# Masking the MLP experts' inputs with a mask row spread by TensorE, in place of masked and transposed rows

## What was changed

TensorE spreads the column `first` (1 where expert 0 is chosen, now bf16) over all partitions: the stationary operand is that column broadcast to 128 x 128, the moving one the bf16 identity. It does so ahead of the second block instead of ahead of the fourth. VectorE then multiplies the high and the low part of the input with the mask out of PSUM; ScalarE's copy and the masked rows `xm` are gone. On VectorE the expert inputs now come ahead of the statistics of the MLP output (`y_stats`). GpSimd's program is unchanged.

```diff
-        first = sb("first", [P, NT], scope=late)
+        first = sb("first", [P, NT], BF16, late)
...
@@ -711,19 +710,17 @@
                 dve.wait_ge(gate_ps, c + 1)
                 V.tensor_copy(gsc[:], bank[1][:, 0:NT * 2].rearrange("p (i e) -> p i e", e=2)).then_inc(gate_read, 1)
                 dve.drain()
-                V.tensor_tensor(first[:], gsc[:, :, 0], gsc[:, :, 1], ALU.is_ge)
-                dve.drain()
                 if c:
                     dve.wait_ge(xe_ps, c)
-                for i in range(NT):
-                    last = V.tensor_scalar(xm[:, i], xns[:, NT * c + i], first[:, i:i + 1], 1.0, ALU.mult, ALU.mult)
-                last.then_inc(xm_done, 1)
-
-            def expert_low(c):
-                dve.wait_ge(e0_hi, c + 1)
+                V.tensor_tensor(first[:], gsc[:, :, 0], gsc[:, :, 1], ALU.is_ge).then_inc(first_done, 1)
+
+            def expert_input(c):
+
+                dve.wait_ge(xe_ps, c + 1)
                 if c:
                     dve.wait_ge(hid_ps, NMLP * HC * c)
-                V.tensor_tensor(xs_lo[1][:], bank[0][:], xs_hi[1][:].bitcast(F32), ALU.subtract).then_inc(e0_lo, 1)
+                V.tensor_tensor(xs_hi[1][:], bank[0][:], xs_hi[0][:].bitcast(F32), ALU.mult).then_inc(e0_hi, 1)
+                V.tensor_tensor(xs_lo[1][:], bank[0][:], xs_lo[0][:].bitcast(F32), ALU.mult).then_inc(e0_lo, 1)
                 dve.drain()
                 V.tensor_tensor(xs_lo[2][:], xs_lo[0][:].bitcast(F32), xs_lo[1][:].bitcast(F32),
                                 ALU.subtract).then_inc(e1_lo, 1)
@@ -735,11 +732,9 @@
                     V.tensor_tensor(b2_all[:, i], b2_sum[:], b2[:, 2], ALU.add)
                     V.tensor_copy(bo_all[:, i], bo[:])
 
-            def mlp_output(n, c):
+            def mlp_output(c):
                 dve.wait_ge(mlp_ps, c + 1)
                 V.tensor_tensor(y_sb[:, c], bank[7][:], b2_all[:].rearrange("p i d -> p (i d)"), ALU.add).then_inc(mlp_out, 1)
-                dve.drain()
-                y_stats(n, c)
 
             def feature_output(n, c):
                 dve.wait_ge(feat_ps, c + 1)
@@ -814,7 +809,7 @@
                                 ALU.subtract).then_inc(disp_lo, 1)
 
             choose(0)
-            expert_low(0)
+            expert_input(0)
             y_stats(ROWS_A[3], 3)
             rows(ROWS_A[3], 3)
             dve.wait_ge(late_in, LATE_IN)
@@ -823,16 +818,18 @@
             mlp_low(1)
 
             choose(1)
-            mlp_output(ROWS_B[0], 0)
-            expert_low(1)
+            mlp_output(0)
+            expert_input(1)
+            y_stats(ROWS_B[0], 0)
             rows(ROWS_B[0], 0)
             mlp_low(2)
             feature_low(0)
             weigh_values(0)
 
             choose(2)
-            mlp_output(ROWS_B[1], 1)
-            expert_low(2)
+            mlp_output(1)
+            expert_input(2)
+            y_stats(ROWS_B[1], 1)
             rows(ROWS_B[1], 1)
             feature_output(ROWS_C[0], 0)
             mlp_low(3)
...
@@ -1030,9 +1030,6 @@
 
             def mlp_hidden(c):
                 for k in range(NMLP * HC):
-                    if k == HC - 1:
-                        act.wait_ge(xe_ps, c + 1)
-                        A.copy(xs_hi[1][:], bank[0][:]).then_inc(e0_hi, 1)
                     act.wait_ge(hid_ps, NMLP * HC * c + k + 1)
                     A.activation(hid[:, k], bank[2 + k % 4][:], ACT.Relu, bias=b1[:, k:k + 1]).then_inc(hid_done, 1)
 
@@ -1392,9 +1389,13 @@
                         pe.wait_ge(e0_hi, c + 1)
                     if k == 2 * HC:
                         pe.wait_ge(e1_hi, c + 1)
-                    if k == HC - 1:
-                        pe.wait_ge(xm_done, c + 1)
-                        rows_transposed(lambda i: xm[:, i]).then_inc(xe_ps, 1)
+                    if k == 1:
+                        pe.wait_ge(xa_lo, c + 1)
+                        pe.wait_ge(first_done, c + 1)
+                        for i in range(NT):
+                            last = mm(bank[0][:, i * P:(i + 1) * P], first[:, i:i + 1].to_broadcast([P, P]), identb[:],
+                                      start=True, stop=True)
+                        last.then_inc(xe_ps, 1)
                     if k >= 4:
                         pe.wait_ge(hid_done, NMLP * HC * c + k - 3)
                     out, at = bank[2 + k % 4][:], slice(k % HC * P, (k % HC + 1) * P)
```

More of the change, by code:

```diff
@@ L156, in two_layers @@
         ws12_lo = sb("ws12_lo", [D, 2, SH], F32R, late)
-        xm = sb("xm", [P, NT, D], scope=late)
         xb_hi = sb("xb_hi", [P, S], F32R, late)
@@ L218, in two_layers @@
             "xa_ps", "xa_done", "xa_hi", "xa_lo", "xe_ps", "xb_ps", "xb_done", "xb_low", "xc_ps", "xc_done"))
-        gate_ps, xm_done, e0_hi, e0_lo, e1_hi, e1_lo = (sem(n) for n in (
-            "gate_ps", "xm_done", "e0_hi", "e0_lo", "e1_hi", "e1_lo"))
+        gate_ps, first_done, e0_hi, e0_lo, e1_hi, e1_lo = (sem(n) for n in (
+            "gate_ps", "first_done", "e0_hi", "e0_lo", "e1_hi", "e1_lo"))
         gate_read = sem("gate_read")
@@ L843, in _ @@
             choose(3)
-            mlp_output(ROWS_B[2], 2)
-            expert_low(3)
+            mlp_output(2)
+            expert_input(3)
+            y_stats(ROWS_B[2], 2)
             rows(ROWS_B[2], 2)
@@ L852, in _ @@
             dispatch(0)
-            mlp_output(ROWS_B[3], 3)
+            mlp_output(3)
+            dve.drain()
+            y_stats(ROWS_B[3], 3)
             expert_hidden(0, 0, 2)
```

## What the kernel has to compute

```python
def _L0_ffn_ref(x, gate_w, w1, b1, w2, b2, sw1, sb1, sw2, sb2):
    xf = x.reshape(-1, D)                       # x is the layer norm of the residual stream
    gate_scores = xf @ gate_w.T                 # two experts
    gate_probs = jax.nn.softmax(gate_scores, axis=-1)
    top1 = jnp.argmax(gate_probs, axis=-1)
    one_hot = jax.nn.one_hot(top1, N_ROUTING, dtype=xf.dtype)
    masked = xf[None, :, :] * one_hot.T[:, :, None]
    h = jax.nn.relu(jnp.einsum('end,edh->enh', masked, w1) + b1[:, None, :])
    expert_out = jnp.einsum('enh,ehd->end', h, w2) + b2[:, None, :]
    routing_output = expert_out.sum(axis=0)
    shared = jax.nn.relu(xf @ sw1 + sb1) @ sw2 + sb2
    return (routing_output + shared).reshape(B, S, D)
```

## The kernel as it stood

| | |
|---|---|
| time, median of 3 runs | 576.2 us (575.3 to 577.73) |
| the profiled execution | 576.53 us, span 574.7 us |
| granted TensorE clock, mean | 0.994 |
| TensorE matmul busy | 541.5 us (94%) |
| VectorE busy | 369.9 us (64%) |
| GpSimd busy | 346.1 us (60%) |
| ScalarE busy | 330.9 us (58%) |
| `xm` maskings, VectorE | 16 of 282 ns, from 374.3 to 450.9 us |
| their transposes, TensorE | 16, median 272 ns |

### Profiler output for the unedited kernel

How to read it: one execution, slowest core, us unless ns; L and a number is a source line. 1 busy time by engine, 2 the same in 40 slices (tenths; PEclk the granted TensorE clock), 3 DMA queues, 4 the chain that set the end, 5 groups by cost and what they waited for, 6 DMA issues and landing times.

```text
span 574.7 us, 10455 instructions
## 1 busy us (share of the span) xinstructions
PE 541.5 (94%) x3656; PEld 388.6 (68%) x3656; DVE 369.9 (64%) x993; ACT 330.9 (58%) x848; POOL 346.1 (60%) x469
## 2 busy tenths in 40 slices
PE   3689999999999999999999999999999999999996
PEld 2355576666666666576666666688878788879875
DVE  3547866778766658666568665268264648757744
ACT  2357676676676766676766667484554536362340
POOL 2566676577886687896668885133116474755613
PEclk9979999999999999999999999999999999999999
DMA  7441112332221211111111110000000000000001
GB/s 169 127 102 66 56 47 93 126 120 73 74 85 38 74 38 55 57 38 56 56 37 66 47 47 29 0 2 2 1 0 1 2 1 1 2 1 19 19 2 37
DMA packets 20084, 26.78 MB, mean 47 GB/s; under 512 B 3456, under 2 KB 10752, under 8 KB 19776
## 3 DMA queue, kind: packets, MB, share of 16 engines
q1 hardware_dynamic: 19840, 25.07, 13.4%
q10 hardware_dynamic: 192, 1.05, 0.8%
HBM read 8.28 MB, written 1.05 MB: 16 GB/s over the span
## 4 chain that ended last, share of the span: by engine, by line
PE 65%; POOL 12%; DVE 9%; DMA 4%; ACT 4%; issue 3%; DVEq 1%; SPq 0%; POOLq 0%
PE banks L1372 11%; PE banks L1172 10%; PE banks L1165 10%; PE banks L1220 9%; POOL probs L438 5%; DMA rope_s<-rope_b 4%; PE banks L1231 4%; POOL k_rot L430 2%; PE banks L1154 2%; DVE rope_b L624 2%; PE banks L1453 1%; PE banks L1455 1%; PE banks L1454 1%; PE banks L1481 1%; POOL q_rot L430 1%
## 5 line engine op out<-in xcount | busy, mean ns | idle before, releaser
L438 POOL TENSOR_SCALAR probs<-probs,recip 128x512 f32<-128x512 f32 (+3 forms) x256 | 133.4, 536 | 52.5 <-DVE recip L636 52.3
L938 ACT ACTIVATE probs<-banks,negmax 128x512 f32<-128x512 f32 (+3 forms) x256 | 132.3, 526 | 48.9 <-DVE negmax L630 47.4
L630 DVE TENSOR_REDUCE negmax<-banks 128x2 f32<-128x1024 f32 (+3 forms) x128 | 102.1, 818 | 52.9 <-PE banks L1165 52.7
L1172 PEld LDWEIGHTS banks<-ident,probs 128*128 128x128 f32 x640 | 69.6, 141 | 68.5 <-issue 37.6
L1172 PE MATMUL banks<-ident,probs 128*128 128x128 f32 x640 | 97.7, 284 | 5.8 <-POOL probs L438 3.7
L1165 PE MATMUL banks<-k_rot,q_rot 64*128 64x256 f32 (+3 forms) x512 | 97.7, 480 | 1.6 <-POOL k_rot L430 1.6
L411 POOL TENSOR_TENSOR rstd<-vareps,minus_half 128x4 f32<-128x4 f32 x27 | 27.7, 1025 | 84.3 <-DVE vareps L578 84.2
L1220 PE MATMUL banks<-pt,lat_tok 128*64 128x256 f32 (+3 forms) x512 | 76.0, 439 | 0.0
L430 POOL TENSOR_TENSOR q_rot<-rope_a,rope_s 128x512 f32<-128x512 f32 x32 | 41.0, 1280 | 39.3 <-DMA rope_s<-rope_b 39.3
L949 ACT COPY pt<-banks 128x512 f32<-128x512 f32 x64 | 38.0, 593 | 41.5 <-PE banks L1172 41.5
L624 DVE TENSOR_TENSOR rope_b<-banks,rope 128x512 f32<-128x512 f32 x64 | 44.0, 688 | 16.9 <-PE banks L1139 13.3
(11 more groups left out here) (174 smaller groups left out, 955.4 us busy)
## 6 DMA issues: line engine op xcount, KB each, us to landing
rope_s<-rope_b SPq DMA_DIRECT2D x128, 128.0 KB, 2.0
w<-in_w SPq DMA_DIRECT2D x2, 768.0 KB, 4.3
rope<-in_rope ACTq DMA_DIRECT2D x4, 256.0 KB, 6.1
x_sb<-in_x SPq DMA_DIRECT2D x4, 256.0 KB, 5.5
we<-in_we SPq DMA_DIRECT2D x2, 512.0 KB, 3.7
wqk_raw<-in_wqk SPq DMA_DIRECT2D x12, 64.0 KB, 2.1
out_x<-x_sb SPq DMA_DIRECT2D x3, 256.0 KB, 2.3
wvu<-in_wvu SPq DMA_DIRECT2D x1, 512.0 KB, 5.3
```

Source lines behind the costliest of these rows:

```text
L438: last = nc.gpsimd.tensor_scalar(cols, cols, recip[:, par, k, u:u + 1], 1.0, ALU.mult, ALU.mult)
L630: V.tensor_reduce(negmax[:, par, k], score_ps[k % 2][:, :, 0:n], AX.X, ALU.max, negate=True).then_inc(max_done, 1)
L938: last = A.activation(probs[par][:, u, query_tile_at(j):query_tile_at(j + 1)], score_ps[k % 2][:, u, 0:P * (j + 1)], ACT.Exp, bias=negmax[ ...
L1172: last = tr(ps[:, at + (j - kt) * P:at + (j - kt + 1) * P], probs[m.parity(ahead)][:, u, query_tile_at(j) + kt * P:query_tile_at(j) + (kt ...
```

## A guess before measuring

TensorE, busy 94% of the span, was taken to bound the stretch, so time moves only by its waits there. 576.2 + 2.6 (ninth blocks) + 0.4 (row chain) - 0.2 (chunk 0) = 579.0 us, between 576.9 and 580.6.

## Measured

About level: a run takes 0.34% more time than it did.

The changed kernel takes 578.03 us (median of 18 runs, 575.89 to 580.35), the kernel before 576.56 us in the same comparison (18 runs, 573.43 to 578.38). The ratio is 1.0034 with a 95% interval of 1.002 to 1.0047: slower by 1.5 us by the medians and by 2 us by that ratio, less than 0.5%.

A forecast was written before the change was run, and what follows sets the result against it.

The forecast's parts named there:

- the subtraction comes late and TensorE waits for it at the ninth block of the first layer: Chunks 1 to 3: GpSimd's subtraction, behind the power of later statistics, ready near 402.2; TensorE would reach the block near 400.4.
- Its size, 1.8 us of wait and a ninth block 0.8 to 0.9 us later, 2.6 us in all: First layer, chunks 1 to 3: wait of about 1.8 us, block 0.8 to 0.9 later than before, about 2.6 us together.
- the rows on VectorE come later, by 1.3 us, and cost about 0.4 us: VectorE's row chain delayed by some 1.3 us; the transposes of the attention input behind it add perhaps 0.4 us.
- chunk 0 gains 0.2 us: Chunk 0, subtraction first on GpSimd: mask needed two blocks earlier, which gives back most of the saving; 0.2 us gained.
- the kernel would be at 573.5 us if the subtraction didn't hold TensorE: Strongest other side: waits and shorter spreads save about 0.9 us in each of three chunks; faster by over 0.5%: chance 0.08.

## Looking back

### Why the prediction was right, and where its sum was off

The forecast was 579.0 us, a loss of 2.8, with a chance of 0.48 for slower by over 0.5% and 0.44 for within 0.5%. The change measured 578.03 us against 576.56, ratio 1.0034 (1.002 to 1.0047): the way and the cause were as forecast, the loss was about half, and of the two classes the slightly less likely one came.

The main cause is the order of VectorE's work, which the change altered together with the mask. It puts three passes over the expert inputs ahead of the row statistics of the MLP output. GpSimd takes the power of those statistics first and only then subtracts for the high part of expert 1's input. With the statistics alone put back in front, and the new mask kept, the MLP stage (from the attention's last output product to the first product of the 16 experts) took 103.49 us instead of 106.21. The kernel before, with nothing changed but this order, went from 104.58 to 114.25 us in the stage and measured 584.12 us against 575.16. The mask itself is no loss: with the old order the stage is 1.09 us shorter than before in one trace of each, though over the whole kernel the gain isn't resolved (574.59 against 575.16 us, ratio 0.9959 to 1.0002).

Step by step, by the stage (104.58 us before, 106.21 after):

- **That the subtraction comes late and TensorE waits for it at the ninth block of the first layer: right.** The wait is there in chunks 1, 2 and 3, 1.0 us each. With the subtraction put ahead of the power it was gone, and the stage took 105.44 us.
- **Its size, 1.8 us of wait and a ninth block 0.8 to 0.9 us later, 2.6 us in all: more than twice too large.** The wait is 1.0 us. Counted from the start of the chunk's gate product, the ninth block came at 7.75 us before (401.39 - 393.64) and at 7.96 after (400.44 - 392.48), 0.21 later; 0.23 and 0.26 in chunks 2 and 3, 0.70 together. Behind the wait the second matmul followed the first by 0.34 us and not by 0.23, which the forecast didn't count: 0.10 to 0.11 more in each chunk, so 1.0 in all. Three terms were mis-sized, together 0.62 us a chunk. The subtraction was priced at 1.51 us, which it took in the kernel before, where a VectorE pass with both inputs in SBUF was running as it began; it measured 1.26 (0.25 less). Some of VectorE's passes start closer to each other than they are long, for instance 394.51 to 395.12 with 0.69 us each: from the start of the output addition to the end of the statistics it took 4.26 us, where the forecast had 4.47 (0.21 less). And the addition followed the start of the comparison by 0.08 us and not 0.24 (0.16 less).
- **That the rows on VectorE come later, by 1.3 us, and cost about 0.4 us: right in kind, with the delay too large and the cost too small.** Counted from the gate product, the residual addition of chunk 1 started at 8.14 us before (401.78 - 393.64) and at 8.85 after (401.33 - 392.48), 0.71 later. Chunk 1 lost nothing by that; chunks 2 and 3 lost 0.40 us each, 0.8 in all. The transposes of the attention input waited 1.35 us in chunk 2 where they had waited 0.96, and the last product of the projection in chunk 3 waited 0.71 where it had waited 0.39.
- **That chunk 0 gains 0.2 us: right.** It measured 0.17 (21.64 us before, 21.47 after, from the attention's last output product to the next gate product), with a wait of 0.52 us for the mask.
- **That the kernel would be at 573.5 us if the subtraction didn't hold TensorE: wrong.** Without that wait it measured 576.01 us against 575.16, no faster than before. The step left out what stands behind: the row chain holds TensorE next, for 2.3 us in chunk 2, and the clock fell behind that wait, which cost another 1.18 us.

So -0.17 in chunk 0, +1.0 at the ninth blocks and +0.8 behind them give the 1.63 us. The forecast had -0.2, +2.6 and +0.4: errors of -1.6 and +0.4 partly cancelled, so the total came out better than its largest term, and that part is luck.

### What to carry to other kernels

When a change moves a piece of work on one engine, list everything that hangs on the work it overtakes, on every engine and in that engine's own fixed order; here a subtraction that had no data dependency on the statistics was held by them. Test the new operation and the new order apart: the mask gained 1.1 us in the stage and the order lost 2.7. Removing one wait is worth only the distance to the next one, so look up what the released engine will meet.

### What the runs showed of the hardware

**Here a wait of 2 us of TensorE cost more than itself.** In the MLP stage its granted clock stayed at 1.00 behind waits of 1.0 and 1.35 us in the changed kernel. It fell to 0.50, from 2.4 to 1.2 GHz, behind a wait of 2.29 us (subtraction moved ahead of the power) and behind all three waits of 2.0 us (the kernel before with only VectorE's order changed), though TensorE was all but continuously busy on both sides of them. Matmuls of 512 columns then followed each other at 0.43 us and not 0.23. It cost 1.18 us in the first of these runs and 1.55 in chunk 1 of the second. The Trainium skill, page "TensorE: Matmul & The Clock Gate", section "What's actually happening", has a clock that is halved or full by how busy the array has been lately; the traces agree with these two levels. The forecast had no term for it.

**VectorE and GpSimd get in each other's way in SBUF.** Four row-wise subtract-and-scale operations (`yv`) took 2.05 us while the subtraction ran on GpSimd, and 1.11 or 1.12 us where it had already ended. The two-input pass over SBUF for expert 1's low part took 0.69 us alone, 1.29 beside the subtraction where that came ahead of the power, and up to 1.58 where the statistics came ahead of the expert inputs. The one that began second paid: in the kernel before, the pass began first (398.99, 0.69 us) and the subtraction took 1.51; with the subtraction first (424.42) it took 1.30, and the pass (424.98) 1.29. A pass with one input in PSUM (L723) took its usual 0.68 us beside it. The Trainium skill, "GPSIMD Engine Reference", section "Specifications", says that the two share SBUF interfaces and contend for VectorE instructions in a 2-port mode or with two SBUF inputs; the durations agree. This is why moving the subtraction freed `yv` of 0.9 us but lengthened the pass ahead of the statistics by 0.6.
